# A GRU with an int8 layer behind it: the second pair's columns loaded earlier, 18 of its products taken between the weight pieces, and one GpSimd wait

### Which function is being tuned?

```python
def cell(h, x):
    gi = x @ W_ih + b_ih
    gh = h @ W_hh + b_hh
    i_r, i_z, i_n = jnp.split(gi, 3, axis=-1)
    h_r, h_z, h_n = jnp.split(gh, 3, axis=-1)
    r = jax.nn.sigmoid(i_r + h_r)
    z = jax.nn.sigmoid(i_z + h_z)
    n = jnp.tanh(i_n + r * h_n)
    h_new = (1.0 - z) * n + z * h
    return (h_new, h_new)
...
q, in_scale = per_token_quant_int8(hs)
acc = jnp.einsum('bsk,nk->bsn', q, weight, preferred_element_type=jnp.int32)
out = x + (acc.astype(jnp.float32) * in_scale * w_scale[:, 0] + bias).astype(jnp.float16)
```

### Which lines change?

The load of pair 1's columns (`x_raw[:, 1]`) is issued behind piece 4, not behind piece 9, and ScalarE rounds them behind piece 5, not behind piece 9. Of pair 1's 24 matmuls 18 move in among pieces 7 to 11 (counted from 0), six behind piece 7 and three behind each later one; six stay behind the transpose. Their order becomes k outer, i inner. Two matmuls on the constant tile `warm` are added at piece 4. GpSimd waits for VectorE's sum of the biases before its first `make_t`.

```diff
--- before.py
+++ after.py
@@ -285,7 +285,7 @@
                 sp.dma_start(wih[:, i, k], W_ih[i, k]).then_inc(wih_loaded[piece], 16)
                 if piece == 3:
                     load_x0(1)
-                if piece == 9:
+                if piece == 4:
                     load_x(1, 1)
             sp.wait_ge(wih_loaded[7], 16)
             sp.dma_start(h[:, 0], h0[:]).then_inc(h0_loaded, 16)
@@ -362,6 +362,7 @@
 
             split_x_lo(1, 1)
             pool.wait_ge(wih_lo_ready, len(PIECES))
+            pool.wait_ge(biases_ready, 1)
             make_t(T3)
             make_t(T1)
             pool.wait_ge(t_ready, 2)
@@ -484,7 +485,7 @@
                     act.activation(x_hi[:, 0, part], x_raw[:, 0, part], ACT.Copy).then_inc(x0_hi_ready, 1)
                 act.wait_ge(wih_loaded[piece], 16)
                 act.activation(wih_hi[:, k, i * RZ:(i + 1) * RZ], wih[:, i, k], ACT.Copy).then_inc(wih_hi_ready, 1)
-                if piece == 9:
+                if piece == 5:
                     split_x_hi(1, 1)
             def split_t_hi(i, count):
 
@@ -1166,9 +1167,24 @@
                 if k == K - 1 and part == 2:
                     last.then_inc(gi_done[i], 1)
 
+            def second_gi(n):
+
+                k, i = n // 2, n % 2
+                if n == 0:
+                    pe.wait_ge(x_lo_ready, 1)
+                for part, (xs, ws) in enumerate(PARTS):
+                    last = pe.matmul((ps_ffn, ps_gi_d)[i][:], xs[:, 1, k], ws[:, k, i * RZ:(i + 1) * RZ],
+                                     start=(k == 0 and part == 0), stop=(k == K - 1 and part == 2))
+                if k == K - 1:
+                    last.then_inc(gi_done[i], 1)
+
+            def keep_warm(n):
+
+                for _ in range(n):
+                    pe.matmul(ps_ffn[:], warm[:, 0:P], warm[:], start=True, stop=True)
+
             pe.wait_ge(warm_ready, 1)
-            for _ in range(WARM):
-                pe.matmul(ps_ffn[:], warm[:, 0:P], warm[:], start=True, stop=True)
+            keep_warm(WARM)
             for piece in range(len(PIECES)):
                 pe.wait_ge(wih_hi_ready, piece + 1)
                 if piece == 6:
@@ -1177,19 +1193,22 @@
                 if piece in (0, 6):
                     pe.wait_ge(x0_lo_ready, piece // 6 + 1)
                 first_gi(piece, 1)
-                if piece == 0:
-                    for _ in range(3):
-                        pe.matmul(ps_ffn[:], warm[:, 0:P], warm[:], start=True, stop=True)
+                if piece in (0, 4):
+                    keep_warm(3 if piece == 0 else 2)
                 if piece > 0:
                     pe.wait_ge(wih_lo_ready, piece)
                     first_gi(piece - 1, 2)
+                if piece == 7:
+                    second_gi(0)
+                if piece >= 7:
+                    second_gi(piece - 6)
             pe.wait_ge(wih_lo_ready, len(PIECES))
             first_gi(len(PIECES) - 1, 2)
             pe.wait_ge(ident_ready, 1)
             pe.wait_ge(h0_loaded, 16)
             transpose_h(0, 0)
-            gi_matmuls(1, 1, 0, range(K))
-            gi_matmuls(1, 1, 1, range(K))
+            second_gi(6)
+            second_gi(7)
 
             def body(trip):
                 for s in range(BODY):
```

### What does the profiler show before the change?

The page is one execution under the profiler, slowest core; times in us unless marked ns, Lnnn a source line. Parts: engine busy times, 40 slices in busy tenths (PEclk is TensorE's granted clock), DMA queues, the critical chain, the costliest instruction groups (busy, mean ns, idle before and its releaser), DMA issues.

```text
span 657.7 us, 10651 instructions
## 1 busy us (share of the span) xinstructions
PE 651.2 (99%) x3463; PEld 366.1 (56%) x3463; DVE 508.1 (77%) x1106; ACT 151.4 (23%) x338; POOL 301.0 (46%) x365
## 2 busy tenths in 40 slices
PE   8999999999999999999999999999999999999997
PEld 5555565555655555555555655655555655655543
DVE  6879778778777878778777777887778787786776
ACT  6522113121221312112121221312213121121111
POOL 1872444463543644444553543644435544532224
PEclk9999999999999999999999999999999999999999
DMA  9520111110111102111021111102111020121111
GB/s 325 226 65 0 33 33 49 34 49 31 48 32 48 48 16 64 32 32 48 25 55 32 41 38 48 48 16 64 32 32 48 16 64 32 32 65 33 33 32 49
DMA packets 18960, 33.64 MB, mean 51 GB/s; under 512 B 3072, under 2 KB 4224, under 8 KB 18944
## 3 DMA queue, kind: packets, MB, share of 16 engines
q1 hardware_dynamic: 18784, 33.24, 17.4%
q10 hardware_dynamic: 160, 0.20, 0.1%
HBM read 25.03 MB, written 8.39 MB: 51 GB/s over the span
## 4 chain that ended last, share of the span: by engine, by line
PE 97%; DMA 1%; SPq 1%; DVE 1%; issue 0%; ACT 0%; DVEq 0%
PE ps_rz L918 35%; PE ps_gi_rz L1021 21%; PE ps_n L925 17%; PE ps_gi_n L1021 9%; PE ps_ffn L942 4%; PE ps_gi_d L1021 3%; PE ps_hT L898 2%; PE ps_gi_rz L890 2%; PE ps_hT L934 1%; DMA wih<-W_ih 1%; PE ps_gi_n L890 1%; SPq L285 1%; PE ps_gi_rz L949 1%; PE ps_ffn L890 0%; PE ps_gi_d L890 0%; DVE wih_lo L567 0%
## 5 line engine op out<-in xcount | busy, mean ns | idle before, releaser
L918 PE MATMUL ps_rz<-whh_rz,hT 128*64 128x512 f32 x1024 | 233.8, 598 | 0.0
L425 POOL TENSOR_TENSOR zh<-rz,h 128x256 f32<-128x256 f32 x64 | 46.8, 731 | 312.1 <-ACT rz L517 312.1
L918 PEld LDWEIGHTS ps_rz<-whh_rz,hT 128*64 128x64 f32 x1024 | 67.8, 136 | 133.1 <-issue 110.0
L925 PE MATMUL ps_n<-whh_n,hT 128*64 128x256 f32 x1024 | 121.4, 379 | 0.0
L925 PEld LDWEIGHTS ps_n<-whh_n,hT 128*64 128x64 f32 x1024 | 73.5, 137 | 64.3 <-issue 36.6
L517 ACT ACTIVATE rz<-ps_rz 128x512 f32<-128x512 f32 x64 | 38.2, 597 | 248.8 <-DVE ps_rz L815 248.8
L815 DVE TENSOR_TENSOR ps_rz<-ps_rz,gi 128x512 f32<-128x512 f32 x64 | 44.8, 699 | 46.1 <-PE ps_rz L918 45.9
L477 ACT ACTIVATE hT<-ps_hT 128x256 f32<-128x256 f32 x64 | 24.5, 384 | 121.8 <-PE ps_hT L898 121.8
L1021 PE MATMUL ps_gi_rz<-wih_hi,x_hi 128*128 128x512 f32 x112 | 49.9, 446 | 0.0
L523 ACT ACTIVATE ps_n<-ps_n 128x256 f32<-128x256 f32 x64 | 23.6, 368 | 112.4 <-DVE ps_n L837 112.4
L356 POOL TENSOR_TENSOR x_lo<-x_raw,x_hi 128x512 fp32r<-128x512 f32 x31 | 40.0, 1290 | 11.3 <-ACT x_hi L466 11.3
(11 more groups left out here) (174 smaller groups left out, 1093.7 us busy)
## 6 DMA issues: line engine op xcount, KB each, us to landing
x_raw<-x_cols SPq DMA_DIRECT2D x31, 256.0 KB, 2.6
x_tok<-x SPq DMA_DIRECT2D x62, 128.0 KB, 2.6
out<-y_tok SPq DMA_DIRECT2D x61, 128.0 KB, 2.3
wih<-W_ih SPq DMA_DIRECT2D x12, 256.0 KB, 4.6
whh_rz<-W_hh_rz SPq DMA_DIRECT2D x4, 512.0 KB, 7.6
whh_n<-W_hh_n SPq DMA_DIRECT2D x2, 512.0 KB, 9.4
bias_rows<-biases SPq DMA_DIRECT2D x1, 768.0 KB, 5.6
x_raw<-x_cols SPq DMA_DIRECT2D x2, 128.0 KB, 3.2
```

The costliest lines, as they stand in the source:

```text
L425: pool.tensor_tensor(zh[:], rz[:, HALF:RZ], h[:, s % 2], ALU.mult).then_inc(zh_ready, 1)
L918: last = pe.matmul(ps_rz[half * B:(half + 1) * B, :], hT[:, slot, 2 * j + kh], whh_rz[:, i, half * RZ:(half + 1) * RZ], start=(i == 0), st ...
L925: last = pe.matmul(ps_n[half * B:(half + 1) * B, 0:HALF], hT[:, slot, 2 * j + kh], whh_n[:, i, half * HALF:(half + 1) * HALF], start=(i == ...
```

### How long did it take before?

| | |
|---|---|
| time, median of 3 runs | 659.78 us (659.14 to 659.82) |
| the profiled execution | 659.44 us, span 657.7 us |
| PE busy | 651.2 us (99%), 3463 instructions |
| DVE, ACT, POOL busy | 508.1, 151.4, 301.0 us |
| the chain that ended last, by engine | PE 97%, DMA 1%, SP's queue 1%, DVE 1% |
| PE's granted clock | 9 (90% or more of full speed) in each of 40 slices |

### What was expected?

TensorE, busy 99% of the span, was taken to bound the kernel. About 1.0 us given back and 1.0 us of new waits summed to about zero, so 659.7 us was predicted, range 658.8 to 660.5.

### Faster or slower?

Change in run time: +0.13%.

The changed kernel takes 660.61 us (median of 21 runs, 659.42 to 661.54); the kernel before, over 21 runs, takes 659.63 us (659.06 to 660.44). It is slower: the ratio is 1.0013 with a 95% interval of 1.0007 to 1.0019, and the medians are 0.98 us apart. The profiled executions took 660.57 us (span 658.7) and 659.44 us (span 657.7).

A forecast was written before the change was run, and what follows sets the result against it.

The forecast's parts named there:

- The forecast of the start: TensorE's weight pieces before step 0: 1.0 us given back against 1.0 us of new waits, each uncertain by 0.4 us.
- about 1.0 us given back at the last pieces of `W_ih`: TensorE's idle 0.51 us before piece 10 and 0.33 us before the last matmul filled, plus some 0.2 us for slower starts.
- 1.0 us of new waits at pieces 5 and 6: TensorE: piece 5's first matmul moves from 9.39 to about 9.9; piece 6 ready at about 11.1, another 0.5 us.
- the sentence that the weight sums start about 1.2 us later: GpSimd before step 0: its wait delays the weight sums about 1.2 us; they still end before step 0 needs GpSimd.
- what was to spare only at VectorE: VectorE stood idle 0.84 us before step 0's first gate sum, so freeing its biases' sum gains nothing at the end.
- The fall of the clock: Waits at pieces 5 and 6 lower the clock; some 14 matmuls take twice 0.23 us: 663 us; slower by over 0.2%: 0.09.

The follow-up runs named there:

- the kernel before with the same length: Kernel before plus only the two added matmuls at piece 4, with the second of two waits for the same count left out; 659.85 us, ratio 0.9997.

### Why the prediction missed

The forecast was 659.7 us, with 660.5 as its upper end; the changed kernel took 660.61. The main cause of the 0.98 us that the traces show: GpSimd became late for the gates. The change makes GpSimd wait for VectorE's sum of the biases, and in the same stroke makes the biases land later, so in the profiled execution GpSimd's weight sums started 3.03 us later (18.27 instead of 15.24 us), its share of step 0's gates came 1.23 us later, and TensorE lost 0.51 us from step 0 to step 1 and 0.09 us more from step 2 to step 3. That is 0.60 of the 1.03 us by which the profiled last step began later. The way from step 0 to step 1 was 9.25 us again (9.24 before, 9.75 changed) with the wait taken out, and also with the loads of the biases issued one piece earlier, where the load itself took 0.8 us less too. The wait alone, in the kernel before, left it at 9.24. So the wait alone costs nothing, and without it later biases (their sum at 16.72 us) cost nothing there; the two together do.

How much they cost differs between executions. In two variants that kept the early columns, the late issue and the wait (one with the products put back and without the two added matmuls, one only without these two matmuls), nothing was lost from step 0 to step 1, and 0.13 and 0.26 us from step 2 to step 3. In these two and in the changed kernel a sum of VectorE's that waits for GpSimd began 4.10 to 4.27 us into step 2, in the five other kernels 3.90 to 3.92. So GpSimd's lateness shows in all three, at a cost of 0.13 to 0.60 us in their profiles.

- The forecast of the start held in the profiled execution. It set about 1.0 us given back at the last pieces of `W_ih` against 1.0 us of new waits at pieces 5 and 6. Piece 5's first matmul was forecast at about 9.9 us and came at 9.88; piece 6's at about 11.1 and came at 10.92; both idle times at the last pieces went; and step 0 began 0.05 us later, where 0 was forecast. The five profiles with the early columns put step 0 at 21.25 to 22.10, the three without at 21.09 to 21.36; how much of that difference is the loads of each execution, single profiles don't tell. That the start came out even in this one may be luck.
- The step that failed is the sentence that the weight sums start about 1.2 us later and still end before step 0 needs GpSimd. For the wait alone it was right: put into the kernel before, the wait moved the sums back by 1.11 us and left GpSimd 0.49 us idle before the gates. But the forecast took the biases' landing from the trace of before, where their sum starts at 15.77 us; in the changed kernel it started at 17.43. Of these 1.66 us, 0.75 come of the issue: the load is issued once piece 7 has landed, and the columns (pair 1's 256 KB of `x`) now go ahead of piece 7, so it was issued at 10.94 instead of 10.19. The other 0.91 us are the load itself, which took 6.5 us instead of 5.6; in the seven other profiles it took 5.1 to 6.0, so this part belongs to the execution. GpSimd went from its sums to its share of the gates without a pause, at 27.8 us, where ScalarE's result had called it at 26.4. Without the 0.91 us the sums would have started some 2.1 us later than before (an estimate from these numbers), still more than was to spare. The forecast had moved pieces 5 to 9 back by 0.7 us itself, and did not follow this to what hangs on piece 7.
- It put a number on what was to spare only at VectorE, 0.84 us before step 0's gate sum. That held, 0.95 us after. GpSimd had 1.30 us to spare ahead of the gates; the forecast's 1.2 us fit into that, the 3.03 us did not.
- The fall of the clock, given as the way to a slower time, did not happen: behind the waits at pieces 5 and 6 the changed kernel's matmuls start 0.23 us apart again (11.26, 11.49, 11.72), as before, and the granted clock was 1.00 up to 650 us in the windows of both profiles.
- Left open: 0.33 us that the changed kernel loses over the loop, from about step 18 on some 0.035 us in each four steps, in the middle of one group of products and without a wait in the records. It showed in four of five profiles with the early columns, with 0.33 to 0.43 us, and in none of the three without them. It is not the length of TensorE's program: the kernel before with the same length did not lose it, and the change with the products put back did. The change without its two added matmuls did not lose it either. Whether it belongs to the kernel or to the execution, one profile of each doesn't tell.
- Left open as well: the times of the runs don't separate these parts. With the biases earlier the kernel took 660.17 us, without the wait 660.04, without the two matmuls 660.57, and their intervals overlap the changed kernel's. The four variants with the early columns stood 0.42 to 0.64 us over the kernel before measured beside them, also the two in which GpSimd was in time (0.42 without the wait, 0.55 with the biases earlier); the two variants without the early columns stood 0.13 us over it and 0.09 us under it. So by the medians about half of the 0.98 us stays when GpSimd is in time, and whether the early columns cost that by themselves, at the start or in the loop, is not shown. The attribution to GpSimd rests on the traces.

### What carries over to other kernels?

Where a load moves up in a queue, follow not only the loads that it passes but every issue that waits for one of them: here the columns delayed piece 7, piece 7 released the biases, and a new wait hung the weight sums on the biases. A new wait on an engine that is far off the critical path should be priced against that engine's idle time ahead of its next call (1.30 us here), with the releaser's time after the change, not before it. And lateness on such an engine need not show at the first call: in the changed kernel without its two added matmuls GpSimd's weight sums started at 17.20 us instead of 15.24, the way from step 0 to step 1 stayed at 9.24 us, and 0.26 us were lost two steps later.

### What did the hardware show that was not expected?

VectorE's sum of the biases took 2.42 us beside GpSimd's weight sums (kernel before) and 0.69 us with GpSimd held back (changed kernel). The Trainium skill, page "SBUF — State Buffer", section "SBUF: two separate sides", says that a VectorE operation with two SBUF inputs and a GpSimd operation that reads SBUF exclude each other from a shared port pair: the one that starts first holds it for its whole instruction. The two durations agree with that. Yet freeing VectorE was worth nothing here, since it was idle behind it in both cases: with the wait taken out of the changed kernel the sum took 2.22 us, and VectorE still stood idle 0.83 us before the gate sum.

The 768 KB of the biases took 5.6 us from issue to landing before and 6.5 us in the changed kernel; in that execution the transfers fell to 263 GB/s between 13 and 14 us, where they moved 389 GB/s before. Without the two added matmuls it was 5.6 us again, from an issue at 10.72 us, and in the eight profiles it was 5.1 to 6.5 us, with the changed kernel's the longest. So the additional 0.9 us does not come with the change each time; what makes it is not shown.
